# Tile 1's softmax peaks subtracted by VectorE straight from PSUM, with new orders of the engines' work, new PSUM banks and new filler matmuls

### Which function is being tuned?

```python
def attention(x, ctx):                    # 16 heads of 8, 64 keys for each batch
    scores = einsum('bhqd,bhkd->bhqk', Q, K) / sqrt(8)
    weights = softmax(scores)             # exp(scores - max) / sum
    return (weights @ V) @ W_O.T + b_O

def experts(x):                           # 8 routing heads, 2 x 32 keys, 1024 experts
    x_norm = x * rsqrt(mean(x * x) + EPS) * norm_w
    q = (x_norm @ wq).reshape(B, T, 8, 2, 128)
    sim = einsum('bthpd,hkpd->pbthk', q, keys)
    s1, i1 = top_k(sim[0], 16);  s2, i2 = top_k(sim[1], 16)
    all_scores = s1[..., :, None] + s2[..., None, :]
    final_scores, pk = top_k(all_scores, 16)      # 16 of 256 pairs, for each head
    final_idx = take(i1 * 32 + i2, pk)
    hidden = gelu(einsum('btd,bthkd->bthk', x_norm, expert_down[final_idx]))
    return einsum('bthk,bthkd->btd', hidden * relu(final_scores), expert_up[final_idx])

x = x + attention(layernorm(x), ctx)
x = x + experts(layernorm(x))
```

### What was edited?

- LIFTED no longer has the two halves of tile 1. For these, VectorE subtracts the peak from PSUM (shift_scores, as for tile 0) and writes the scores to SBUF; ScalarE's two copy_scores and GpSimd's two shift_raw of tile 1 are gone.
- The step lists of TensorE, ScalarE, GpSimd and VectorE are in another order throughout, with the same other steps. The order of sums (SUMMED) of tiles 0 to 2 changes with them.
- Nearly all products have other PSUM banks.
- The fillers stand at other products; their number goes from 23 to 27, beside the 7 warm-ups.

The diff, with the banks and the middle of the lists left out:

```diff
@@ -55,12 +55,12 @@
 HOMES = {(3, 7): 'attn', (3, 5): 'kv', (3, 0): 'q', (2, 7): 'x', (2, 5): 'keys', (2, 3): 'wq1', (1, 5): 'wq0'}
 DIRECT = [[], [], [], []]
 START = [7, 7, 6, 6]
-SUMMED = [[1, 3, 2, 0], [3, 2, 0, 1], [0, 2, 1], [2, 3, 1]]
+SUMMED = [[3, 2, 1, 0], [0, 3, 2, 1], [2, 0, 1], [2, 3, 1]]
 GATHERS = [1, 1, 2, 4]
 OUT_ORDER = [0, 2, 1, 3]
 TOTAL = -1
 MERGES = {0: [(4, 5), (4, 6), (4, TOTAL)], 1: [(4, 5), (4, 6), (4, TOTAL)], 2: [(4, 5), (4, 3), (4, 7)], 3: [(4, 5)]}
-LIFTED = [(2, 0), (2, 1), (3, 0), (3, 1), (1, 0), (1, 1)]
+LIFTED = [(2, 0), (2, 1), (3, 0), (3, 1)]
 
...
@@ -83,35 +83,36 @@
 WARM_UPS = 7
 
 KEEP_WARM = {
-    ('attn', 1): 1, ('attnT', 3): 2, ('hidden', 3, 1): 1, ('kept', 0, 0): 1, ('kv', 0): 1, ('norm', 3): 1,
-    ('pairs', 0, 0): 1, ('pairs', 0, 2): 2, ('pairs', 1, 2): 2, ('pairs', 1, 3): 1, ('pairs', 3, 4): 1, ('q', 0): 1,
-    ('q', 1): 1, ('q', 2): 1, ('y', 0): 4, ('y', 1): 2,
+    ('hidden', 1, 0): 1, ('kept', 1, 1): 2, ('kv', 0): 2, ('kv', 1): 1, ('norm', 1): 2, ('pairs', 0, 3): 1,
+    ('pairs', 0, 5): 1, ('pairs', 1, 3): 1, ('pairs', 1, 4): 1, ('pairs', 1, 5): 3, ('pairs', 2, 2): 1,
+    ('pairs', 2, 4): 1, ('pairs', 2, 5): 1, ('probs', 2, 0): 1, ('q', 0): 2, ('scores', 0, 0): 1,
+    ('simsT', 1, 0): 1, ('simsT', 2, 1): 1, ('y', 0): 1, ('y', 1): 1, ('y', 2): 1,
 }
 
...
-    ('attn', 0): 7, ('attn', 1): 0, ('attn', 2): 4, ('attn', 3): 5, ('attnT', 0): 0, ('attnT', 1): 0,
...
+    ('attn', 0): 7, ('attn', 1): 3, ('attn', 2): 2, ('attn', 3): 6, ('attnT', 0): 5, ('attnT', 1): 5,
...
@@ -554,28 +555,28 @@
 
             masks = [0] * SLOTS
-            warm_up(); project_kv(0); turn_y(0); project_q(0); turn_y(1); score(0); project_kv(1); turn_y(2)
-            project_q(1); project_q(2); turn_scores(0, 0); score(1); turn_scores(0, 1); attend(0, 0); fold_keys(0)
-            attend(0, 1); turn_heads(0, 0); fold_keys(1); turn_heads(0, 1); turn_y(3); score(2); turn_attn(0)
-            turn_scores(1, 1); project_q(3); project_out(0); turn_fold(); turn_scores(1, 0); attend(1, 1); score(3)
-            attend(1, 0); turn_norm(0); turn_heads(1, 1); turn_heads(1, 0); similarities(0); turn_attn(1)
...
-            lower(3, 2); lower(3, 0); pair(3, 1); lower(3, 3); gather(2, 1, TOTAL); gather(3, 1, 0)
-            gather(2, 0, TOTAL); lower(3, 1); gather(3, 0, 0); gather(3, 1, 7); gather(3, 0, 7); gather(2, 0, 4)
-            gather(2, 1, 4); gather(3, 0, TOTAL); gather(3, 1, TOTAL); mix(2, 0); gather(3, 1, 4); gather(3, 0, 4)
-            mix(2, 1); mix(3, 1); mix(3, 0)
+            warm_up(); project_kv(1); project_kv(0); turn_y(0); project_q(0); turn_y(1); score(0); turn_y(2)
+            project_q(1); score(1); turn_y(3); turn_scores(0, 1); turn_scores(0, 0); project_q(3); project_q(2)
+            attend(0, 1); attend(0, 0); turn_scores(1, 1); turn_heads(0, 1); turn_heads(0, 0); score(2); fold_keys(0)
+            turn_attn(0); fold_keys(1); turn_scores(1, 0); project_out(0); score(3); attend(1, 0); attend(1, 1)
+            turn_fold(); turn_scores(2, 1); turn_norm(0); turn_heads(1, 0); turn_heads(1, 1); turn_scores(2, 0)
+            similarities(0); turn_attn(1); turn_scores(3, 1); attend(2, 1); attend(2, 0); turn_scores(3, 0)
...
+            mix(1, 1); lower(3, 3); pair(3, 1); mix(1, 0); pair(3, 0); lower(3, 1); gather(2, 0, TOTAL)
+            gather(3, 1, 7); gather(3, 1, 4); lower(3, 0); gather(2, 1, TOTAL); gather(3, 0, 7); gather(3, 0, 4)
+            gather(3, 0, 0); gather(3, 1, TOTAL); gather(3, 0, TOTAL); gather(3, 1, 0); gather(2, 0, 4)
+            gather(2, 1, 4); mix(3, 0); mix(2, 0); mix(2, 1); mix(3, 1)
...
@@ -698,23 +699,23 @@
-            set_up(); copy_y(0); copy_q(0); copy_y(1); copy_y(2); copy_q(1); copy_q(2); exps(0, 0); exps(0, 1)
-            copy_heads(0, 0); copy_scores(1, 1); copy_heads(0, 1); copy_scores(1, 0); copy_fold(); copy_y(3)
-            copy_attn(0); copy_scores(2, 0); copy_q(3); exps(1, 1); copy_scores(2, 1); exps(1, 0); copy_heads(1, 1)
-            copy_sim_w(); copy_x1(0); copy_heads(1, 0); copy_norm(0); copy_scores(3, 0); copy_scores(3, 1)
-            copy_sims(0); copy_attn(1); copy_high(0); exps(2, 1); exps(3, 0); exps(2, 0); exps(3, 1)
-            copy_simsT(0, 1); copy_heads(2, 0); copy_heads(2, 1); copy_norm(1); copy_heads(3, 1); fetch_gelu()
...
-            find_below(3, 4); gelu(3, 1); keep(3, 5); keep(3, 4); find_below(3, 2); find_below(3, 0)
-            find_below(3, 3); keep(3, 0); find_below(3, 1)
+            set_up(); copy_y(0); copy_q(0); copy_y(1); copy_q(1); copy_y(2); copy_y(3); exps(0, 1); exps(0, 0)
+            copy_q(2); copy_heads(0, 1); copy_heads(0, 0); exps(1, 1); copy_q(3); copy_scores(2, 0); copy_attn(0)
+            copy_scores(2, 1); exps(1, 0); copy_fold(); copy_heads(1, 0); copy_scores(3, 1); copy_heads(1, 1)
+            copy_sim_w(); copy_norm(0); exps(2, 1); copy_scores(3, 0); exps(2, 0); copy_sims(0); copy_high(0)
+            copy_heads(2, 1); copy_attn(1); copy_x1(0); exps(3, 1); copy_heads(2, 0); exps(3, 0); fetch_gelu()
+            copy_heads(3, 0); copy_simsT(0, 1); copy_x1(1); copy_heads(3, 1); copy_norm(1); copy_simsT(0, 0)
...
+            keep(2, 3); copy_simsT(3, 0); find_below(3, 5); find_below(3, 4); keep(3, 5); gelu(2, 1)
+            find_below(3, 2); keep(3, 4); find_below(2, 1); find_below(3, 3); find_below(3, 1); find_below(3, 0)
+            keep(3, 0)
...
             pool.wait_ge(pool_step, step(nc.gpsimd.memset(neg_half[:], -0.5)))
-            root_in(0); set_up_bias(); root_in(1); add_bias(0); add_bias(3); set_up(); add_bias(1); shift_raw(1, 1)
-            round_spread(); shift_raw(1, 0); add_bias(2); root_attended(0); shift_raw(2, 0); shift_raw(2, 1)
-            shift_raw(3, 0); shift_raw(3, 1); split(0); root_attended(1); pair_few(0, 1); pair_cands(0, 1)
-            pair_cands(0, 0); pair_few(0, 0); split(1); outer(0, 7); root_attended(2); pair_few(1, 1)
...
-            merge(2, 2); resume(0, 7); resume(2, 7); merge(3, 0); resume(3, 6); resume(3, 7); resume(2, 6)
+            root_in(0); set_up_bias(); root_in(1); set_up(); add_bias(3); add_bias(2); add_bias(1); add_bias(0)
+            round_spread(); shift_raw(2, 1); root_attended(0); shift_raw(2, 0); shift_raw(3, 1); shift_raw(3, 0)
+            split(0); pair_few(0, 1); pair_few(0, 0); root_attended(1); pair_cands(0, 1); pair_cands(0, 0); split(1)
+            root_attended(2); outer(0, 7); pair_cands(1, 1); root_attended(3); pair_few(1, 1); merge(0, 0)
...
+            outer(3, 6); pair_cands(3, 0); merge(2, 1); outer(2, 7); merge(3, 0); outer(3, 7); merge(2, 2)
+            resume(2, 7); resume(2, 6); resume(3, 7); resume(3, 6)
...
             nc.vector.memset(zeros[:], 0.0).then_inc(zeros_ready, 1)
-            norm_in(0); scale_in(0); norm_in(1); scale_in(1); block_k(0); block_v(0); scale_in(2); find_peak(0, 0)
-            shift_scores(0, 0); find_peak(0, 1); shift_scores(0, 1); block_k(1); scale_in(3); find_peak(1, 1)
-            find_peak(1, 0); divide(0); block_v(1); find_peak(2, 0); find_peak(2, 1); norm_attended(0)
-            scale_attended(0); find_peak(3, 0); find_peak(3, 1); divide(1); sort(0, 1); norm_attended(1)
-            scale_attended(1); sort(0, 0); find_first(0, 1); divide(2); find_rest(0, 1); sort(1, 1); find_first(0, 0)
...
-            find_rest(3, 1); mask(2, 6); finish(0); add_kept(2, 0); add_kept(2, 2); find_first(3, 0); find_rest(3, 0)
-            add_kept(2, 1); gate(1, 1); gate(1, 0); mask(2, 7); mask(3, 6); finish(1); add_kept(3, 2); mask(3, 7)
-            add_kept(3, 3); add_kept(3, 1); gate(2, 0); gate(2, 1); gate(3, 1); gate(3, 0); finish(2); finish(3)
+            norm_in(0); block_k(1); scale_in(0); norm_in(1); scale_in(1); block_k(0); block_v(1); block_v(0)
+            scale_in(2); scale_in(3); find_peak(0, 1); find_peak(0, 0); shift_scores(0, 1); shift_scores(0, 0)
+            find_peak(1, 0); find_peak(1, 1); shift_scores(1, 1); shift_scores(1, 0); divide(0); find_peak(2, 0)
+            find_peak(2, 1); norm_attended(0); find_peak(3, 1); scale_attended(0); find_peak(3, 0); divide(1)
+            sort(0, 1); sort(0, 0); norm_attended(1); scale_attended(1); divide(2); find_first(0, 1)
...
+            find_rest(2, 0); mask(2, 6); gate(0, 0); gate(0, 1); add_kept(2, 2); find_rest(3, 1); find_first(3, 0)
+            add_kept(2, 0); find_rest(3, 0); finish(0); mask(3, 6); mask(2, 7); gate(1, 1); add_kept(3, 2)
+            gate(1, 0); add_kept(2, 1); mask(3, 7); finish(1); add_kept(3, 3); add_kept(3, 1); gate(3, 0); gate(2, 0)
+            gate(2, 1); gate(3, 1); finish(2); finish(3)
```

More of the change, by code:

```diff
@@ new lines @@
+    ('attnT', 2): 4, ('attnT', 3): 7, ('fold',): 4, ('heads', 0, 0): 4, ('heads', 0, 1): 7, ('heads', 1, 0): 5,
+    ('heads', 1, 1): 6, ('heads', 2, 0): 6, ('heads', 2, 1): 3, ('heads', 3, 0): 0, ('heads', 3, 1): 3,
+    ('hidden', 0, 0): 1, ('hidden', 0, 1): 5, ('hidden', 1, 0): 7, ('hidden', 1, 1): 7, ('hidden', 2, 0): 5,
```

(41 more changed lines are left out.)

32 lines of the change are left out of this document (7 added, 25 removed).

### Where does the old version spend its time?

One profiled execution on the slowest core, in us unless ns is written; L12 is line 12 of the kernel. 1 busy time (PEld: TensorE's weight loads), 2 busy tenths in 40 slices (PEclk: granted clock), 3 DMA queues, 4 the chain that ended last, 5 costly groups with the idle time before them and its releaser, 6 DMA issues.

```text
span 88.6 us, 1977 instructions; the slowest of 8 cores (87.7 to 88.6 us)
## 1 busy us (share of the span) xinstructions
PE 81.4 (92%) x580; PEld 54.5 (61%) x580; DVE 70.9 (80%) x303; ACT 66.9 (76%) x112; POOL 60.6 (68%) x126
## 2 busy tenths in 40 slices
PE   4969999999999999899988799999999699999990
PEld 1324765755764976535553438765854588589980
DVE  1059993955777999899999999999999889899431
ACT  2324359698899999999999999999989979920000
POOL 2036506988999999999978999999999944300000
PEclk9999999999999999999999999999999999999999
DMA  0989998000000000001903979748399950896011
GB/s 16 267 138 302 324 287 309 24 0 0 7 7 0 4 0 0 0 0 35 200 13 59 178 148 183 142 81 155 59 194 205 190 102 0 163 194 117 7 47 41
DMA packets 3722, 9.30 MB, mean 105 GB/s; under 512 B 384, under 2 KB 1792, under 8 KB 3584
## 3 DMA queue, kind: packets, MB, share of 16 engines
q0 software_dynamic: 1440, 5.24, 31.3%
q1 hardware_dynamic: 1856, 3.61, 14.2%
q10 hardware_dynamic: 416, 0.33, 1.2%
HBM read 3.67 MB, written 0.26 MB: 44 GB/s over the span
## 4 chain that ended last, share of the span: by engine, by line
POOL 38%; PE 27%; DMA 13%; issue 12%; ACT 4%; DVE 3%; POOLq 0%; ACTq 0%
DMA probsT<-scores 9%; PE psum L536 7%; POOL few L776 6%; PE psum L549 6%; POOL cands L795 6%; POOL probsT L830 5%; POOL cands L776 5%; POOL sims_hl L767 4%; DMA x_and_y<-in_x 4%; POOL cands L801 3%; PE psum L517 3%; POOL x_and_y L808 2%; POOL scores L822 2%; PE psum L507 2%; POOL rstd L750 2%
## 5 line engine op out<-in xcount | busy, mean ns | idle before, releaser
L693 ACT ACTIVATE below<-psum,cut 128x1024 bf16<-128x1024 f32 x26 | 28.6, 1148 | 0.8 <-PE psum L507 0.7
L507 PE MATMUL psum<-spread,simsT 128*128 128x512 f32 x52 | 18.6, 457 | 0.4 <-ACT kept L698 0.3
L1028 DVE SCALAR_TENSOR_TENSOR scores<-psum,scores 128x1024 f32<-128x1024 f32 x14 | 17.1, 1220 | 0.8 <-PE psum L517 0.4
L517 PE MATMUL psum<-below,below_ident 128*128 128x512 bf16 x52 | 15.1, 383 | 1.4 <-ACT below L693 1.2
L507 PEld LDWEIGHTS psum<-spread,simsT 128*128 128x128 f32 x52 | 8.9, 190 | 4.4 <-DVE scores L1028 1.1
L822 POOL TENSOR_TENSOR scores<-scores,peak 128x512 f32<-128x512 f32 x6 | 6.2, 1043 | 4.5 <-ACT scores L639 4.5
L497 PEld LDWEIGHTS psum<-xnT,downT 128*128 128x128 f32 x64 | 8.1, 191 | 0.8 <-issue 0.2
L497 PE MATMUL psum<-xnT,downT 128*128 128x128 f32 x64 | 8.6, 277 | 0.0
L808 POOL TENSOR_TENSOR scores<-sims 128x1024 f32<-128x1024 f32 x4 | 8.2, 2043 | 0.0
L517 PEld LDWEIGHTS psum<-below,below_ident 128*128 128x128 bf16 x52 | 3.5, 97 | 7.6 <-ACT below L693 5.5
L549 PE MATMUL psum<-up,geluT 128*128 128x128 f32 x64 | 7.9, 276 | 0.0
(11 more groups left out here) (114 smaller groups left out, 184.9 us busy)
## 6 DMA issues: line engine op xcount, KB each, us to landing
probsT<-kept POOLq DMA_DIRECT2D x3, 512.0 KB, 4.6
wqT<-in_wqT SPq DMA_DIRECT2D x1, 1024.0 KB, 9.4
probsT<-wqT POOLq DMA_DIRECT2D x2, 512.0 KB, 5.5
probsT<-scores POOLq DMA_DIRECT2D x2, 512.0 KB, 6.4
spread_f<-in_spread SPq DMA_DIRECT2D x1, 512.0 KB, 10.6
downT<-in_downT SPq DMA_DIRECT2D x1, 512.0 KB, 11.4
up<-in_up SPq DMA_DIRECT2D x1, 512.0 KB, 12.1
probsT<-keys_and_folded POOLq DMA_DIRECT2D x1, 512.0 KB, 4.9
```

The lines of the kernel that those rows point to most:

```text
L507: mm = pe.matmul(ps[:, s * BANK:(s + 1) * BANK], simsT[:, t, h, :], spread[:, s * BANK:(s + 1) * BANK], start=True, stop=h in DIRECT[t], s ...
L517: mm = pe.matmul(bank(b + s), below_ident[:], below[:, b // 2, s * BANK:(s + 1) * BANK], start=False, stop=True, skip_group_check=True)
L693: nc.scalar.activation(below[:, p.bank // 2, :], p.ps[:], ACT.Relu, scale=-1.0, bias=cut[:, t, h:h + 1]).then_inc(below_ready[p.bank // 2], 1)
L1028: ins = nc.vector.scalar_tensor_tensor(total, p.ps[:], 0.0, total, ALU.max, ALU.add)
```

### How long did it take before?

| | |
|---|---|
| median of 3 runs | 90.42 us (90.38 to 90.55) |
| time of the profiled execution | 90.49 us |
| span of its slowest core | 88.6 us (cores 87.7 to 88.6) |
| TensorE matmul busy | 81.4 us (92%) |
| VectorE busy | 70.9 us (80%) |
| ScalarE busy | 66.9 us (76%) |
| GpSimd busy | 60.6 us (68%) |
| granted TensorE clock | full (1.0) in every slice |

### What was predicted before the run?

The prediction took a chain across engines over tile 1's scores to bind where the change acts, with ScalarE full from 25 us; 0.9 us less ScalarE work less 0.3 us for fillers gave a 0.6 us gain: 89.8 us, range 88.6 to 91.2.

### Did it help?

New time over old: 1.011, so slower.

The kernel became slower: 91.5 us beside 90.4 us before, a ratio of 1.011 with a 95% interval of 1.006 to 1.016. The times are medians over all runs of a kernel (here 91.21, 91.25, 91.77 and a disturbed 98.30 us), and the ratios with their intervals leave out runs in which one die was slower than the other or the time was over 1.5% above the kernel's fastest. The profiled execution took 91.21 us; the spans of its cores are 88.6 to 89.4 us, beside 87.7 to 88.6 us before.

A forecast was written before the change was run, and what follows sets the result against it.

The forecast's parts named there:

- The chain over tile 1's scores binds, and gets shorter: Opening: a chain across ScalarE, GpSimd and tile 1's exponentials binds; tile 1's scores shifted by about 14.3, not 17.2 us.
- ScalarE has 0.9 us less to do where it never idles: Behind the first copy of similarities: two ScalarE exponentials of 0.62 us less, one 0.35 us copy more; some 0.9 us less.
- Four more fillers cost 0.3 us: TensorE: four more fillers at 382 ns cost 1.5 us, most should fall into waits; 0.3 us charged.
- The tail of gathers and mixes gives nothing: After the last lowered tile: the same nine gathers and four mixes, so no gain.
- The strongest way to the other side: 50 to 60 us: new interleaving and banks add 1.5 us of engine waits, ending at 91.3 us; slower by over 0.2%: 0.33.

### Why was the prediction wrong?

**The main cause.** The loss of about 1 us (ratio 1.011) is the price of the new joint order of the engines behind the first scores, with its banks. The other parts were tried. The mean span of the 8 cores, over a kernel's runs, is 88.2 us before the change and 89.1 us after it. With VectorE subtracting tile 1's peaks in the old orders it was 88.3 us, and with the new start of the lists on top of that again 88.3 us; the changed kernel without 17 of its 27 fillers still had 89.2 us. This is shown by exclusion; orders and banks were not parted from each other. Where the order loses is read from the traces, in medians over the cores. Up to the division of tile 0's attention the kernel is 0.2 us late. TensorE then folds keys before it turns tile 0's attention result, which costs another 0.4 us, and ScalarE's copy of that result stands behind a score copy of tile 2, which idles 0.81 us for its peak on the slowest core, and costs another 0.5 us. So the copy starts at 17.21 instead of 16.15 us, tile 0's normalized rows at 19.74 instead of 18.67 us, the first copy of similarities at 22.66 instead of 21.64 us, and the last addition to the output at 86.88 instead of 85.66 us: 1.0 of the 1.2 us are there at 22 us.

**"The chain over tile 1's scores binds, and gets shorter": the work moved as forecast, but this chain didn't bind.** The busy times of the slowest cores fell by 1.1 us on ScalarE and 2.0 us on GpSimd and rose by 1.5 us on VectorE. Tile 1's scores were forecast to be shifted by 14.3 us (four steps of 0.69 us behind tile 0's 11.8 us would give 14.5 us) and were by 15.0 us, 2.2 us earlier than before. But the last exponential of tile 1 started at 18.11 instead of 18.46 us, only 0.35 us earlier. With VectorE's subtraction alone, in the old orders, the scores were ready 2.0 us earlier (medians) and neither exponential of tile 1 started earlier at all. The chain was not what bound the opening: tile 0's way to its similarities grew by 1.0 us, and the end came late with it.

**"ScalarE has 0.9 us less to do where it never idles": the step that failed.** This term carried the whole gain. The removed copies had been done before 20 us, in time that ScalarE had free. In the old orders the removal lowered its work before 20 us from 10.68 to 9.51 us, all of the 1.2 us, and what was left behind 20 us didn't shrink. With the new orders ScalarE did 1.8 us less before 20 us and had 56.96 instead of 56.26 us left. At 25 us, from where it was taken to be full, the medians over the cores are 51.76 us left before and 51.85 us after. Two exponentials did move ahead of the first copy of similarities, as forecast, but that copy is itself 1.0 us later, and so ScalarE is no further by any fixed time. The term was sized at 0.9 us and measured −0.1 us. Nor did ScalarE stay full: between 25 us and its last step it idles 3.6 us in the changed kernel, and 0.7 us in the kernel before (medians), so work taken off it would not have set the end.

**"Four more fillers cost 0.3 us": not far off.** With 17 of them taken out the mean span stayed (89.2 beside 89.1 us), so nearly all stand in waits. Their full price had been put too high, at 382 ns each: that is how long one record lasts, and the next starts 0.21 to 0.22 us after it at the full rate.

**"The tail of gathers and mixes gives nothing": right.** The last lowered tile is finished 1.2 us later than before (79.32 against 78.12 us, medians over the cores), and from there to the last addition it takes 7.6 us after and 7.5 us before. In front of the tail ScalarE idles 1.48 us once, for a pair behind a mix of tile 1, and 1.1 us once, for a lowered tile behind three gathers; all of the new order behind the first copy of similarities costs 0.2 to 0.3 us (below).

**The strongest way to the other side** was put as the new interleaving making TensorE, VectorE and ScalarE wait for each other by 1.5 us between 50 and 60 us, ending at 91.3 us. The time is close to the measured 91.5 us, but that is luck: between 50 and 60 us none of the three idles for more than 0.2 us in either kernel (medians). The waits that cost lie in the opening, before 22 us.

**How a delay of the opening travels.** From the first copy of similarities to the last addition the kernel before takes 63.9 us, and so do both kernels with its order behind that copy. The changed kernel takes 64.2 us, and the five made from it that change only fillers or the opening take 64.1 to 64.2 us, with the copy anywhere from 22.5 to 28.7 us (medians over the cores). So what the opening loses arrives at the end in full, and the new order behind it adds 0.2 to 0.3 us. The cores of one execution of the changed kernel show the same: here core 4, whose copy is at 22.00 us, beside the 22.84 us of core 1.

```profile
22.00 0.66 ACT L665 ACTIVATE sims<-psum 128x512 f32<-128x512 f32 x1
...
86.20 0.29 DVE L1042 TENSOR_TENSOR spread_f<-psum,x 128x128 f32<-128x128 f32 x1 [0.60 <-PE psum L550]
```

Core 1 (the slowest) has that last addition at

```profile
87.04 0.29 DVE L1042 TENSOR_TENSOR spread_f<-psum,x 128x128 f32<-128x128 f32 x1 [0.60 <-PE psum L550]
```

0.84 us apart at both places: behind 22 us the lists run as one block. Yet an early copy alone isn't enough: with the old opening in front of the new rest the copy came at 21.67 us, as in the kernel before, and the kernel took 1.021 times as long as before.

**What stays open.** No run has won the time back. The split into 1.0 us for the opening and 0.2 to 0.3 us for the rest is read from traces; two kernels joined from one half of each order (old opening with new rest 1.021, new opening with old rest 94.0 us) were both slower than either whole, and took 66.0 and 66.9 us from that copy to the end: each seam makes waits of its own. The split of the opening's loss into TensorE's and ScalarE's order is read from the traces too: with the old start, putting tile 0's attention copy and projection ahead again had tile 0's rows normalized 0.7 us earlier, but delayed other steps and gave 1.028. How much of it the new banks cost wasn't tried.
